# One product for two variances, one convolution tap per slot, and a new deal of sort steps in a one-core audio tower

## The chip, the core and the metric

The kernel runs as one program on one core of a Trainium2 chip. The metric is device time in microseconds of a whole execution. Five engines work side by side, each with an instruction queue of its own: TensorE (PE in the profile, its weight loads are PEld), VectorE (DVE), ScalarE (ACT), GpSimd (POOL) and SyncE (SP, which here only issues DMA). They wait for one another by semaphores that the kernel sets by hand.

## What is computed

The input is 16 sequences of 750 steps and 64 channels. Three layers follow one another:

```python
y = conv1d(x, w_eff, taps=16)                       # 735 positions x 64 channels
h = y + rnn_block(layernorm(y))                     # 2 recurrent layers of width 128
#   per layer: h_t = tanh(A h_(t-1) + B x_t + b);  x = layernorm(x + C h + D x)
out = h + moe(layernorm(h))
#   graph attention over 262144 edges (segment max, exp, segment sums by destination),
#   layernorm of its result, best 2 of 4 experts, gelu MLPs of the experts mixed by a softmax
```

There are four layer norms ahead of the graph part: norm 0 on the convolution, norms 1 and 2 behind the two recurrent layers, norm 3 on h. The mean is folded into the weights ahead of each, so a norm needs the mean of the squares (a matrix product with a matrix of 1/64 or 1/128), an inverse root of it, a spread of the root over the partitions and a multiplication.

## The kernel before

**Stages.** (1) A pipeline over 46 chunks of 16 time steps (16 steps x 16 sequences = 256 columns). It makes the convolution, both recurrences, the four norms and, for each chunk, the rows of the node table that the graph part reads. (2) Beside it VectorE sorts the 262144 edge keys and then searches in them. (3) GpSimd gathers node rows edge by edge in a loop of 67 rounds, while TensorE and ScalarE work out the experts. (4) A tail merges the results.

**Loops and slots.** Stage 1 is written out for i = -3 to 53 (called loop i here) and j = 0 to 15 (slot j). `AHEAD` says which chunk a stage works on in loop i: `conv` is on chunk i+3, layer 0 on chunk i, layer 1 on chunk i-3, the node rows (`gat`) on chunk i-8. So chunk 45 of the convolution is made in loop 42, the last step of layer 0 in loop 45, that of layer 1 in loop 48, and the last node rows in loop 53. In each slot TensorE first makes the next step of each layer (`step`, L1630, 16 columns, needs the tanh of ScalarE, L736), then what `others(i, j)` deals to the slot: mixed products in slots 0 to 2, the four variance products (`variance`, L1684, weights of 32 columns) in slots 3 to 6, spreads of the roots (`spread`, L1703) in slots 6, 7, 11 and 12, the eight taps of the convolution (`convolved`, L1717) in slots 9 to 15 with two taps in slot 15, inputs, node rows (L1745) and the output (L1730). A slot below 10 with a step and nothing else gets one product of zeros (`fill`, L1623), and slot 8 gets three more in some loops.

**VectorE in a loop.** `seeds` (L1268, L1270) reads the four variances from bank 2 and starts the inverse root; it stood in slot 7. The first tap of the next convolution writes the same bank and waits for the first of the two seed instructions. The iterations of the root are twelve dependent instructions on GpSimd (L623 to L631) until the loop in which the sort ends, and on VectorE (`roots`) afterwards. `normed` (slots 8, 9, 13, 14) multiplies, the sum h (L1321) stands in slot 0.

**The sort on VectorE.** `plan()` deals sort steps ("v", one instruction over 1024 or 2048 columns) to the slots by `QUOTA`, leaves slots empty where TensorE turns the keys ("t", four transposes, L1582), and goes on with search steps by `SEARCH_QUOTA`. Before loop 5 (8 x 16 slots from the start) each slot got one sort step whatever the quota says; from there on a loop has room for 12. The sort ended in loop 27. The sort has 349 such steps from loop -3 on.

**GpSimd behind the sort.** For each of 8 searches it issues 23 small gathers (`windows`, L657), which need VectorE's line numbers (L1006). Then come 92 scatters of a column of the node rows (`start_of`, L665), two for each chunk, each pair waiting for that chunk's rows (L784), one gather more, and the loop of stage 3 (L687, L691).

## Time and profile before

| what | us |
|---|---|
| median of 3 runs | 2808.74 |
| lowest and highest | 2801.10 and 2810.82 |
| the profiled execution | 2815.61 |
| its span (first to last instruction) | 2813.9 |
| first gather of stage 3 starts at | 1231.54 |
| from there to the end of the span | 1582.33 |

Busy shares of the span are 64% for TensorE, 53% for VectorE, 29% for ScalarE and 65% for GpSimd, but the stages differ: TensorE is busy all the time from 0.3 ms to 1.1 ms and idle at the end, and GpSimd issues without a break from 1.23 ms to 2.61 ms. The mean granted clock of TensorE is 0.677 of full speed: full (2.4 GHz) from 0.25 ms to 1.07 ms, half (1.2 GHz) or changing before and after that. All times below are microseconds from the start of the span of this execution.

### The profile page before, as it was taken

To read this page: it belongs to the slowest core of one execution; us is meant where nothing else is said; L and a number is where in the kernel's file an instruction comes from. 1 tells how busy PE (TensorE), PEld (TensorE's weight loads), DVE (VectorE), ACT (ScalarE), POOL (GpSimd) and SP (SyncE) were. 2 spreads that over 40 slices of the span, in tenths; PEclk is the share of its full clock that TensorE was granted. 3 is DMA by queue.
4 is the path that set the end of the run, shared out by engine and by line. 5 is a ranking of instruction groups with operands and counts; after the bars stand their busy time and mean duration, and the time that the engine had idled before them with its cause. 6 is when DMAs were issued, how large, how long until landed. Compare 5 with 4: busy or idle time off the path is not lost.

```text
span 2813.9 us, 31574 instructions
## 1 busy us (share of the span) xinstructions
PE 1800.2 (64%) x8122; PEld 1334.3 (47%) x8122; DVE 1484.6 (53%) x4244; ACT 818.4 (29%) x2506; POOL 1835.4 (65%) x1821
## 2 busy tenths in 40 slices
PE   1589999999999999947777777776777000000000
PEld 1467777777777777624545445454545000000000
DVE  7997777777656554343333333333333333333487
ACT  0124555555444443313233332323333000000000
POOL 1775545555375567357777777777777777777783
PEclk9688999999999996755555555555555555555555
DMA  5090000000100000011111111111111111111421
GB/s 141 41 396 1 2 2 2 3 2 2 36 14 11 11 15 3 3 19 31 30 34 31 33 31 34 31 31 34 31 33 31 23 20 19 19 18 19 155 71 24
DMA packets 123359, 104.52 MB, mean 37 GB/s; under 512 B 72868, under 2 KB 111871, under 8 KB 118015
## 3 DMA queue, kind: packets, MB, share of 16 engines
q1 hardware_dynamic: 69919, 72.80, 8.0%
q0 software_dynamic: 46288, 16.47, 6.0%
q10 hardware_dynamic: 7056, 14.02, 1.4%
q8 instruction: 53, 0.87, 0.1%
q14 instruction: 43, 0.35, 0.0%
HBM read 41.52 MB, written 61.57 MB: 37 GB/s over the span
## 4 chain that ended last, share of the span: by engine, by line
PE 34%; POOL 30%; issue 15%; DVE 14%; DMA 5%; ACT 1%; POOLq 0%; DVEq 0%; ACTq 0%; SPq 0%
POOL gathered L691 23%; PE bank L1630 10%; PE bank L1717 6%; DMA gathered<-node_rows,ix_st 5%; POOL ends L701 4%; PE bank L1703 4%; PE bank L1684 3%; DVE keys_a L899 3%; DVE keys_b L899 3%; POOL gathered L687 3%; PE bank L1623 2%; PE bank L1662 2%; PE bank L1582 1%; PE bank L1671 1%; PE bank L1643 1%
## 5 line engine op out<-in xcount | busy, mean ns | idle before, releaser
L691 POOL DMA_INDIRECT gathered<-node_rows,ix_st x938 | 903.0, 963 | 300.2 <-issue 283.4
L736 ACT ACTIVATE ring<-bank,cols 128x16 f32<-128x16 f32 x1472 | 366.7, 274 | 552.2 <-PE bank L1630 523.5
L1630 PEld LDWEIGHTS bank<-ring,params 128*128 128x128 f32 x2940 | 449.5, 201 | 112.9 <-ACT ring L736 62.2
L1359 DVE TENSOR_TENSOR sc_e<-gathered,fil 128x32 f32<-128x32 f32 x134 | 28.8, 215 | 787.6 <-DMA gathered<-node_rows,ix_st 787.6
L1630 PE MATMUL bank<-ring,params 128*128 128x16 f32 x2940 | 429.4, 257 | 2.6 <-ACT ring L736 2.2
L1805 PE MATMUL bank<-XT,params 128*128 x368 | 217.4, 694 | 153.3 <-ACT area L811 153.3
L1819 PE MATMUL bank<-ident,lane_mg 128*128 128x128 f32 x8 | 2.1, 441 | 428.9 <-DVE lane_mg L1402 428.9
L657 POOL DMA_INDIRECT area<-keys,line x184 | 185.8, 1010 | 136.8 <-DVE line L1006 82.8
L1810 PE MATMUL bank<-params,area 128*128 128x64 f32 x736 | 253.2, 448 | 29.5 <-ACT area L811 29.5
L623 POOL TENSOR_TENSOR ring<-ring 128x256 f32<-128x256 f32 x87 | 86.5, 994 | 278.6 <-DVE ring L1270 274.1
L1717 PE MATMUL bank<-XT,wr 128*128 128x256 f32 x736 | 245.5, 432 | 33.0 <-DVE ring L1268 28.3
L1812 PE MATMUL bank<-params,ones 1*128 1x64 f32 x736 | 252.2, 444 | 0.0
L1810 PEld LDWEIGHTS bank<-params,area 128*128 128x128 f32 x736 | 184.3, 311 | 100.3 <-issue 62.5
L1805 PEld LDWEIGHTS bank<-XT,params 128*128 128x128 f32 x368 | 94.4, 317 | 252.8 <-ACT area L811 252.8
L1819 PEld LDWEIGHTS bank<-ident,lane_mg 128*128 128x128 f32 x8 | 1.8, 327 | 429.1 <-DVE lane_mg L1402 429.1
L1812 PEld LDWEIGHTS bank<-params,ones 1*128 1x128 f32 x736 | 183.1, 308 | 43.4
L793 ACT ACTIVATE pex<-arg 128x64 f32<-128x64 f32 x134 | 34.2, 255 | 498.6 <-DVE arg L1370 498.4
L687 POOL DMA_INDIRECT gathered<-node_rows,ix_st x134 | 134.7, 1006 | 41.0 <-issue 41.0
L1703 PE MATMUL bank<-ring,select 128*128 128x256 f32 x368 | 135.6, 454 | 40.1 <-POOL ring L631 28.2
L665 POOL DMA_INDIRECT starts<-rows,place x92 | 92.4, 1004 | 90.8 <-ACT rows L784 65.2
L701 POOL DMA_INDIRECT ends<-states,place x92 | 123.7, 1345 | 35.3 <-issue 27.7
L1717 PEld LDWEIGHTS bank<-XT,wr 128*128 128x128 f32 x736 | 123.7, 202 | 40.7 <-issue 35.0
(384 smaller groups left out, 3339.3 us busy)
## 6 DMA issues: line engine op xcount, KB each, us to landing
states<-lane_src SPq DMA_DIRECT2D x24, 1024.0 KB, 25.4
gathered<-node_rows,ix_st POOLq DMA_INDIRECT x1072
states<-dump SPq DMA_DIRECT2D x136, 96.0 KB, 1.9
experts_out<-area ACTq DMA_DIRECT2D x47, 256.0 KB
XT<-experts_out SPq DMA_DIRECT2D x3, 2944.0 KB, 10.2
starts<-lane_src SPq DMA_DIRECT2D x4, 1024.0 KB, 7.1
area<-keys,line POOLq DMA_INDIRECT x184, 2.3
area<-experts_out SPq DMA_DIRECT2D x1, 2944.0 KB, 23.9
```

The source lines that it names most:

```text
L657: pool.indirect_dma_start(win[:, k % 4, n, :], None, keys_lines, bass.IndirectOffsetOnAxis(ap=line[:, k, n:n + 1], axis=0))\
L687: pool.indirect_dma_start(G[:, k, 0, :], None, table, bass.IndirectOffsetOnAxis(ap=ix_st[:, k, 0:1], axis=0), bounds_check=last_node, oob_ ...
L691: pool.indirect_dma_start(G[:, k, u, :], None, table, bass.IndirectOffsetOnAxis(ap=ix_st[:, k, u:u + 1], axis=0))\
L701: pool.indirect_dma_start(ends[:, b, :], None, states_d, bass.IndirectOffsetOnAxis(ap=place[:, 1, b:b + 1], axis=0), bounds_check=last_pla ...
L736: act.activation(hs[l][:, c % 3, j * B:(j + 1) * B], bank[STEP_BANK[l][c % 2]][:, j * B:(j + 1) * B], ACT.Tanh, bias=cols[:, B_B + l:B_B + ...
L899: did(dve.tensor_tensor(out=o, in0=a, in1=b, op=op))
L1630: mm(bank[STEP_BANK[l][c % 2]][:, j * B:(j + 1) * B], aw[:, l, :], before_, start=False, stop=True, skip_group_check=True)\
L1703: mm(to, select[:, k, :], nw[:, 3, :], start=True, stop=True).then_inc(s_rb[k], 1)
L1717: last = mm(bank[2][:, 0:W], wr[:, tap, :], XT[:, c * W + 2 * tap * B:c * W + 2 * tap * B + W], start=(tap == 0), stop=(tap == TAPS // 2 - 1))
L1805: mm(bank[e][:, 0:W], w1s[:, e, :], XT[:, ds(c * W, W)], start=True, stop=True).then_inc(s_hidp, 1)
L1810: mm(bank[4 + q][:, e * C:(e + 1) * C], hid[:, e, q * P:(q + 1) * P], w2s[:, e, :], start=True, stop=False)
L1812: last = mm(bank[4 + q][:, e * C:(e + 1) * C], ones[0:1, :], b2row[:, e * C:(e + 1) * C], start=False, stop=True)
```

## The change

1. The squares of norm 3 (computed from partitions 64 to 127) are written to partitions 0 to 63 of the buffer that holds norm 0's squares in partitions 64 to 127, and one product with 64 columns of weights (`mean_pair`) gives both variances. It stands in slot 3. The variances of norms 1 and 2 move to slots 4 and 5, so slot 6 keeps one spread alone. The rows of bank 2 that belong to a norm are renumbered (`QUARTER`).
2. The seeds move from slot 7 to slot 6. Norm 3's multiplication moves from slot 14 to 13.
3. Taps: one in each of slots 8 to 15.
4. The quota of a full loop is 13 sort steps in place of 12. The first three loops get 6 each (`FILLING_QUOTA`) in place of 16, and loops 0 to 4 get 13 in place of 16.
5. `fill` is for slots below 8, with the three more in slot 7. From slot 8 on, a slot that has a step and nothing else gets one product of zeros into the convolution's bank (`idle_tap`). This happens only when the convolution is over, in loops 43 to 48.

The sort now ends in loop 29 in place of 27.

```diff
-        QUOTA = [1, 1, 1, 1, 1, 1, 1, 0, 0, 1, 1, 1, 1, 0, 0, 1]
-        SEARCH_QUOTA = [1, 0, 0, 0, 0, 1, 1, 0, 0, 1, 1, 1, 1, 0, 0, 1]
-        SEARCH_SLOTS = (0, 5, 6, 9, 11, 12, 15)
+        def pairs(i):
+
+            return min(max(i + AHEAD["v0"] + 1, 0), NCH + AHEAD["v0"] - AHEAD["v3"])
+        QUOTA = [1, 1, 1, 1, 1, 1, 0, 1, 0, 1, 1, 1, 1, 0, 1, 1]
+        FILLING_QUOTA = [0, 1, 1, 0, 0, 1, 0, 0, 0, 0, 1, 0, 1, 0, 0, 1]
+        SEARCH_QUOTA = [1, 0, 0, 0, 0, 1, 0, 1, 0, 1, 1, 1, 1, 0, 1, 1]
+        SEARCH_SLOTS = (0, 5, 7, 9, 11, 12, 14)
...
-                    quota = QUOTA if sorted_in is None else SEARCH_QUOTA
+                    quota = FILLING_QUOTA if at < 3 * STEPS else QUOTA if sorted_in is None else SEARCH_QUOTA
                     if kind in "vl":
-                        room = 3 * quota[at % STEPS] if at >= 8 * STEPS else 3
+                        room = 3 * quota[at % STEPS]
...
+            def squared_half(k, i, to, of):
+                if pairs(i - 1):
+                    act.wait_ge(s_var[0], pairs(i - 1))
+                act.activation(to, of, ACT.Square).then_inc(s_sq[k], 1)
...
-                            squared(0, c, bank[2][:, 0:W])
+                            squared_half(0, i, sq[C:P, 0, :], bank[2][C:P, 0:W])
...
-                            squared(3, c, XT[:, c * W:(c + 1) * W])
+                            squared_half(3, i, sq[0:C, 0, :], XT[C:P, c * W:(c + 1) * W])
...
-                    if j == 7 and i in NEWTON:
+                    if j == 6 and i in NEWTON:
                         seeds(i)
-                    if j in (8, 9, 13, 14):
-                        normed({8: 1, 9: 0, 13: 2, 14: 3}[j], i)
+                    for k in {8: (1,), 9: (0,), 13: (2, 3)}.get(j, ()):
+                        normed(k, i)
...
+            def idle_tap(i):
+
+                pe.wait_ge(s_seed, 2 * (i + 3) - 1)
+                mm(bank[2][:, 0:W], mean128[:, :], zeros[:, :], start=True, stop=True)
...
+            def variance_pair(i):
+                if pairs(i) == pairs(i - 1):
+                    return 0
+                for k in (0, 3):
+                    if through(f"v{k}", i):
+                        pe.wait_ge(s_sq[k], through(f"v{k}", i))
+                bank_2(i)
+                if i > NEWTON[0]:
+                    pe.wait_ge(s_seed, 2 * (i + 2) - 1)
+                mm(bank[2][0:64, W:2 * W], mean_pair[:, :, :].rearrange("p k n -> p (k n)"), sq[:, 0, :],
+                   start=True, stop=True).then_inc(s_var[0], 1)
                 return 1
...
-            TAPS_AT = {9: (0,), 10: (1,), 11: (2,), 12: (3,), 13: (4,), 14: (5,), 15: (6, 7)}
+            TAPS_AT = {8 + tap: (tap,) for tap in range(TAPS // 2)}
...
-                    return variance(0, i, mean64)
+                    return variance_pair(i)
                 if j == 4:
-                    return variance(3, i, mean64)
+                    return variance(1, i, mean128)
                 if j == 5:
-                    return variance(1, i, mean128)
+                    return variance(2, i, mean128)
                 if j == 6:
-                    return variance(2, i, mean128) + spread(1, i)
+                    return spread(1, i)
                 if j == 7:
                     return spread(0, i)
-                if j == 8:
-                    return 0
...
-                    if steps and j < 10:
-                        fill((not more) + (3 if j == 8 and (i < 9 or i % 8 == 0 or i > SORTED_IN and i % 2) else 0), i)
+                    if steps and j < 8:
+                        fill((not more) + (3 if j == 7 and (i < 9 or i % 8 == 0 or i > SORTED_IN and i % 2) else 0), i)
+                    if steps and j >= 8 and not more:
+                        idle_tap(i)
```

**TensorE, a loop in the middle of the sort, slots 4 to 9 before.** "x2" are the steps of the two layers; `mean` is a variance, `select` a spread, `zeros` a product of zeros, `wr` a tap.

```order
L1684 MATMUL bank<-ring,mean 32x256
L1630 MATMUL bank<-ring,params 128x16 x2
L1684 MATMUL bank<-ring,mean 32x256
L1630 MATMUL bank<-ring,params 128x16 x2
L1684 MATMUL bank<-ring,mean 32x256
L1703 MATMUL bank<-ring,select 128x256
L1630 MATMUL bank<-ring,params 128x16 x2
L1703 MATMUL bank<-ring,select 128x256
L1630 MATMUL bank<-ring,params 128x16 x2
L1623 MATMUL bank<-zeros,mean 128x256
L1630 MATMUL bank<-ring,params 128x16 x2
L1717 MATMUL bank<-XT,wr 128x256
```

The same stretch of the changed kernel, slots 3 to 8 (its own line numbers: L1721 is the pair, L1709 a variance, L1740 a spread, L1754 a tap, L1654 the steps):

```order
L1721 MATMUL bank<-ring,mean_pair 64x256
L1654 MATMUL bank<-ring,params 128x16 x2
L1709 MATMUL bank<-ring,mean 32x256
L1654 MATMUL bank<-ring,params 128x16 x2
L1709 MATMUL bank<-ring,mean 32x256
L1654 MATMUL bank<-ring,params 128x16 x2
L1740 MATMUL bank<-ring,select 128x256
L1654 MATMUL bank<-ring,params 128x16 x2
L1740 MATMUL bank<-ring,select 128x256
L1654 MATMUL bank<-ring,params 128x16 x2
L1754 MATMUL bank<-XT,wr 128x256
```

One of four variances and the product of zeros are gone; the slot that held a variance and a spread holds a spread; the tap comes a slot earlier.

**VectorE, from the seeds of loop -2 to those of loop -1, before.** L899 are sort steps, L1268 and L1270 the seeds.

```order
L1268 TENSOR_SCALAR ring<-bank 128x256
L1270 TENSOR_SCALAR ring<-ring 128x256
L899 TENSOR_TENSOR keys_b<-keys_a 128x128x8
L899 TENSOR_TENSOR keys_a<-keys_b 128x256x4 x2
L899 TENSOR_TENSOR keys_b<-keys_a 128x512x2 x2
L899 TENSOR_TENSOR keys_a<-keys_b 128x1024 x2
L899 TENSOR_TENSOR keys_b<-keys_a 128x32x32 x2
L899 TENSOR_TENSOR keys_a<-keys_b 128x64x16 x2
L899 TENSOR_TENSOR keys_b<-keys_a 128x128x8 x2
L899 TENSOR_TENSOR keys_a<-keys_b 128x256x4 x2
L899 TENSOR_TENSOR keys_b<-keys_a 128x512x2
L1268 TENSOR_SCALAR ring<-bank 128x256
```

The same in the changed kernel (L916 the sort steps, L1287 and L1289 the seeds):

```order
L1287 TENSOR_SCALAR ring<-bank 128x256
L1289 TENSOR_SCALAR ring<-ring 128x256
L916 TENSOR_TENSOR keys_a<-keys_b 128x512x2
L916 TENSOR_TENSOR keys_b<-keys_a 128x1024 x2
L916 TENSOR_TENSOR keys_a<-keys_b 128x128x8 x2
L916 TENSOR_TENSOR keys_b<-keys_a 128x256x4
L1287 TENSOR_SCALAR ring<-bank 128x256
```

Sixteen sort steps between two seeds have become six.

**TensorE, loop 44, slots 9 to 15 before,** when the convolution is over:

```order
L1623 MATMUL bank<-zeros,mean 128x256
L1630 MATMUL bank<-ring,params 128x16 x2
L1645 MATMUL bank<-ring,params 128x256
L1745 MATMUL bank<-wg,XT 128x24 x2
L1630 MATMUL bank<-ring,params 128x16 x2
L1643 MATMUL bank<-ring,bd 128x256
L1703 MATMUL bank<-ring,select 128x256
L1630 MATMUL bank<-ring,params 128x16 x2
L1703 MATMUL bank<-ring,select 128x256
L1630 MATMUL bank<-ring,params 128x16 x6
L1730 MATMUL bank<-ring,outw 128x256
```

And of the changed kernel, from the second spread (L1740) on; L1647 is `idle_tap`, L1767 the output:

```order
L1740 MATMUL bank<-ring,select 128x256
L1654 MATMUL bank<-ring,params 128x16 x2
L1647 MATMUL bank<-zeros,mean 128x256
L1654 MATMUL bank<-ring,params 128x16 x2
L1647 MATMUL bank<-zeros,mean 128x256
L1654 MATMUL bank<-ring,params 128x16 x2
L1767 MATMUL bank<-ring,outw 128x256
```

The two bare slots now hold a product of zeros each.

## Rows read from the trace of the kernel before

**Rows 1.** The page, chain of work that ended last: shares by engine

```profile
PE 34%; POOL 30%; issue 15%; DVE 14%; DMA 5%; ACT 1%; POOLq 0%; DVEq 0%; ACTq 0%; SPq 0%
```

**Rows 2.** GpSimd ahead of stage 3: timeline (start, us, instruction, idle before), one line's waits

```profile
1017.60 0.94 POOL L657 DMA_INDIRECT area<-keys,line  x1 [11.17 <-DVE line L1006]
...
1046.68 1.02 POOL L665 DMA_INDIRECT starts<-rows,place  x1 [0.30 <-issue]
...
1231.54 1.02 POOL L687 DMA_INDIRECT gathered<-node_rows,ix_st  x1 [0.48 <-issue]
...
L665 POOL DMA_INDIRECT starts<-rows,place x92: 977/982/1319, 1046.7 to 1228.6; - x92
  ACT rows L784: 65.2, 8
```

**Rows 3.** Timeline of ScalarE in loop 19: tanh pairs, one pair a slot

```profile
540.16 0.50 ACT L736 ACTIVATE ring<-bank,cols 128x16 f32<-128x16 f32 x2 [1.24 <-PE bank L1630]
...
545.81 0.50 ACT L736 ACTIVATE ring<-bank,cols 128x16 f32<-128x16 f32 x2 [0.23 <-PE bank L1630]
546.91 0.50 ACT L736 ACTIVATE ring<-bank,cols 128x16 f32<-128x16 f32 x2 [0.60 <-PE bank L1630]
548.44 0.50 ACT L736 ACTIVATE ring<-bank,cols 128x16 f32<-128x16 f32 x2 [1.03 <-PE bank L1630]
...
549.32 0.50 ACT L736 ACTIVATE ring<-bank,cols 128x16 f32<-128x16 f32 x2
...
558.33 0.50 ACT L736 ACTIVATE ring<-bank,cols 128x16 f32<-128x16 f32 x2 [0.38 <-PE bank L1630]
560.07 0.50 ACT L736 ACTIVATE ring<-bank,cols 128x16 f32<-128x16 f32 x2 [1.24 <-PE bank L1630]
```

**Rows 4.** Timeline of VectorE in the filling: sort steps and seeds

```profile
48.88 2.36 DVE L899 TENSOR_TENSOR keys_a<-keys_b 128x1024 f32<-128x1024 f32 x2
...
76.37 0.42 DVE L1268 TENSOR_SCALAR ring<-bank 128x256 f32<-128x256 f32 x1
...
100.47 0.42 DVE L1268 TENSOR_SCALAR ring<-bank 128x256 f32<-128x256 f32 x1
```

**Rows 5.** Timeline of GpSimd: last root instruction of loop -2, and one of loop 22

```profile
94.25 1.57 POOL L631 TENSOR_TENSOR ring<-ring 128x256 f32<-128x256 f32 x1
...
643.59 0.73 POOL L631 TENSOR_TENSOR ring<-ring 128x256 f32<-128x256 f32 x1
```

**Rows 6.** Stretches: us, busy PE, PEld, DVE, ACT, POOL (instructions), granted clock, DMA

```profile
303.33:750.27 446.94, 446.56 (x2696) 351.85 (x2695) 328.92 (x372) 238.60 (x888) 224.31 (x233) 1.00 0.03 7
750.27:1052.98 302.71, 302.52 (x2006) 240.03 (x2005) 173.75 (x437) 145.35 (x561) 190.73 (x189) 1.00 0.07 13
```

**Rows 7.** Stretches from seeds to seeds: loops 12 and 3

```profile
400.52:421.42 20.90, 20.90 (x125) 16.60 (x124) 19.55 (x20) 11.35 (x45) 13.39 (x12) 1.00 0.01 2
...
197.54:221.80 24.26, 22.08 (x113) 17.85 (x113) 23.89 (x20) 10.07 (x38) 17.76 (x12) 0.85 0.42 170
```

**Rows 8.** Stretches in loop 5: ahead of a fall of the clock, and after it

```profile
236.68:240.09 3.41, 2.31 (x14) 1.34 (x12) 3.38 (x3) 1.46 (x6) 3.20 (x3) 1.00 0.00 0
240.09:250.33 10.24, 7.78 (x26) 6.33 (x27) 5.16 (x7) 2.61 (x8) 6.31 (x10) 0.50 0.01 2
```

**Rows 9.** Stretches of the draining: loop 43, 44 to 46, 47 and 48, 49 to 53; loop 44

```profile
1052.98:1072.95 19.97, 19.83 (x109) 15.79 (x109) 7.88 (x20) 10.48 (x40) 15.21 (x16) 0.91 0.04 4
1072.95:1156.06 83.11, 82.10 (x277) 62.13 (x278) 32.64 (x73) 27.18 (x98) 58.20 (x58) 0.54 0.03 3
1156.06:1191.40 35.34, 33.88 (x141) 25.23 (x142) 13.75 (x36) 11.05 (x40) 3.93 (x4) 0.78 0.02 3
1191.40:1228.56 37.16, 17.54 (x48) 9.48 (x47) 24.36 (x63) 4.47 (x14) 9.07 (x9) 0.56 0.04 6
...
1072.95:1104.39 31.44, 31.44 (x103) 24.32 (x104) 12.50 (x27) 10.64 (x39) 24.13 (x25) 0.50 0.03 3
```

**Rows 10.** Stretch of loop 43 just ahead of the fall of the clock at 1069.5 us

```profile
1066.11:1069.52 3.41, 3.38 (x22) 2.78 (x21) 0.29 (x1) 1.32 (x6) 2.72 (x3) 1.00 0.05 7
```

More of the change, by code:

```diff
@@ L169, in audio_tower_program @@
         mean64 = sb("mean64", [P, P])
+        mean_pair = sb("mean_pair", [P, 2, 32])
         mean128 = sb("mean128", [P, P])
@@ L288, in audio_tower_program @@
         s_sq = [sem(f"square{k}_ready") for k in range(4)]
-        s_var = [sem(f"variance{k}_ready") for k in range(4)]
+        s_var = [sem(f"variance{k}_ready") for k in range(3)]
         s_z = [sem(f"centred{l}_kept") for l in range(2)]
@@ L371, in audio_tower_program @@
         ZEROED = (HEADS + ST) * 16
-        CONSTS = 13
+        CONSTS = 17
+        QUARTER = (0, 2, 3, 1)
         block = ctx.enter_context(nc.Block())
@@ L583, in _ @@
             link.did(pool.memset(mean64[:, :], 0.0))
+            link.did(pool.memset(mean_pair[:, :, :], 0.0))
+            link.did(pool.memset(sq[0:C, 0, :], 0.0))
             link.did(pool.memset(padbig[:, :], 0.0))
@@ L586, in _ @@
             link.link(pool.memset(mean64[C:P, :], 1.0 / C))
+            link.link(pool.memset(mean_pair[C:P, 0, :], 1.0 / C))
+            link.link(pool.memset(mean_pair[0:C, 1, :], 1.0 / C))
             link.link(pool.affine_select(out=ident[:, :], in_=ident[:, :], compare_op=ALU.not_equal, fill=1.0,
@@ L1259, in seeds @@
             def seeds(i):
-                for k in range(4):
+                if pairs(i):
+                    dve.wait_ge(s_var[0], pairs(i))
+                for k in (1, 2):
                     if through(f"v{k}", i):
@@ L1683, in variance @@
                     pe.wait_ge(s_seed, 2 * (i + 2) - 1)
-                mm(bank[2][32 * k:32 * k + 32, W:2 * W], sums[:, 0:32], sq[:, k, :], start=True, stop=True)\
-                    .then_inc(s_var[k], 1)
+                q = 32 * QUARTER[k]
+                mm(bank[2][q:q + 32, W:2 * W], sums[:, 0:32], sq[:, k, :], start=True, stop=True).then_inc(s_var[k], 1)
+                return 1
+            def variance_pair(i):
[9 more added lines that the diff above has]
+                   start=True, stop=True).then_inc(s_var[0], 1)
                 return 1
```

4 lines of the change are left out of this document (2 added, 2 removed).

## The prediction

> **What bounds the kernel now.** I read the page's chain by engine first [rows 1]: TensorE holds 34%, GpSimd 30%, so stages 1 and 3 follow one another. The timeline of GpSimd shows where they meet [rows 2]: the first gather of stage 3 starts at 1231.54, and the rest, 1582.33, holds nothing that the change touches. The whole question is thus when that first gather starts. In the same rows GpSimd gets its last line numbers at 1017.60, needs 29.08 for 23 gathers (to 1046.68), and then 184.86 for the 92 starts and what follows. 65.2 of these are waits for node rows, so the starts without waits need 119.7. Today node rows bind, and behind them is the queue of GpSimd, only 65 us away.
>
> The tanh pairs of ScalarE give the length of each slot [rows 3]. Loop 19 lasts 19.91. An ordinary slot takes 0.88 (548.44 to 549.32), one with a variance 1.10 (545.81 to 546.91), slot 6 with variance and spread 1.53 (546.91 to 548.44), slot 15 with two taps and the output 1.74 (558.33 to 560.07). TensorE sets this: it was busy for 446.56 of 446.94 in loops 8 to 28, and for 302.52 of 302.71 in loops 29 to 42 [rows 6]. Before loop 8 VectorE bounds: 23.89 busy in 24.26 between two seeds of loop 3 [rows 7].
>
> **Slots.** Slot 6 keeps a spread, as ordinary slots hold one product: 1.53 to 0.88, -0.65. Slot 15 loses one tap of two: -0.43, what 256 columns more make of an ordinary slot (1.74 less 1.31). Slot 8 has a tap in place of a product of zeros: 0. A loop on TensorE then takes 19.91 - 1.08 = 18.84. No row shows a product with 64 columns of weights; I take 1.10 for its slot, as with 32 columns, since the stream is the same 256 columns. Its bounds are 0.88 (ordinary) and 1.53 (the dearest slot with a variance); over 46 loops these are 10 us less and 20 more.
>
> The row shows 0.22 more for a slot with a narrow product than for one with a product of 128 columns. The Trainium skill, "TensorEngine Tiling (Array Packing)", section Tiling Modes, says that a change of the tiling mode drains TensorE; 64 columns would be such a change too, so by it the pair stays at 1.10 and the sum as it is, while without it the pair would go to 0.88 and the sum 10 us lower.
>
> **Filling.** Sort steps take 1.18 each (2.36 for two) [rows 4]. The seeds of loop -2 (76.37) stand behind 9 steps in place of 23: 14 x 1.18 = 16.5 earlier. From these seeds to the last root instruction 19.5 pass (76.37 to 94.25 + 1.57) [rows 4, 5], and to the next seeds 24.1 [rows 4]. The twelve root instructions take 0.73 each where VectorE leaves them alone and 1.57 where it doesn't [rows 5], so 8.8 to 18.8. With 6 steps between seeds 10 x 1.18 = 11.8 would go; but the roots stay as a chain, of which 5 go at least. I take 9.4 between these. Loop 0 starts 26 earlier, bounds 21 and 28.
>
> **Loops 0 to 7.** They took 197.66 (105.67 to 303.33). A loop with 12 sort steps kept VectorE busy for 19.55 of 20.90, one with 16 for 23.89 [rows 7]: 1.09 a step, against 1.18 in the filling. With 13 steps VectorE needs 19.55 + 1.14 and the gaps of 0.37 of loop 3 = 21.1. Eight such loops: 169, -28.7. TensorE with its burst of three products (1.3) needs 20.1 and is just hidden.
>
> **Loops 8 to 28.** TensorE needs 18.84, and some 0.5 for each turn of keys and 1.3 for a burst; but VectorE needs 21.1 in every loop with 13 steps. Here the bound changes sides: the saving of 1.08 shows only where VectorE has less to do (turns, merged norms). I take 20.9 on average against 21.28 now (446.94 / 21): -8.5. Bounds: -23 (all of 21 x 1.08) and +4 (21.5 in each). The wait would be that of the first tap, in slot 8, for the seeds in slot 6, which stand behind a sort step; behind that tap on TensorE's queue are both recurrences, so it is paid in full.
>
> A root instruction of GpSimd took 1.57 beside sort steps and 0.73 in a loop with few [rows 5]. The Trainium skill, "SBUF — State Buffer", Summary, has both engines share a pair of ports that one holds for a whole instruction while the other stands still. By this the 13th step could cost a further 0.84 beside itself in each of 21 loops: 18 later. The two stretches of rows 7, where four steps more cost 4.34 in all, speak against it.
>
> **Loops 29 to 42.** No sort step is left to bound; TensorE does. 14 x 1.08 = 15.1; four products of searches move in, one burst out: -14.6 (from 302.71 to 288) [rows 6]. Loop 43 then starts at 1052.98 - 26 - 28.7 - 8.5 - 14.6 = 975.
>
> **Draining.** Now loops 43 to 53 take 175.6 (1052.98 to 1228.56), and from loop 44 on the granted clock is 0.50 to 0.56, with 0.78 in loops 47 and 48 [rows 9]. A loop with a busy TensorE takes 31.44 at half clock [rows 9] against 19.97. The new products of zeros fill the bare slots. If they keep the clock, loops 43 to 45 take 54 (3 x 18), 46 to 48 42, and 49 to 53 36 as now: 132 in all, and the last rows come at 1107. If they don't, 175.6 less 3 x 1.7 = 170, at 1145.
>
> **Where GpSimd takes over.** The last line numbers come in slot 13 of loop 42, about 971. Then 29.1 for the gathers and 119.7 for the starts: first gather at 1120. Rows at 1107 are ahead of the starts that use them, so the 65.2 of waits vanish, but not the full 120 of stage 1 reach the end. Gain: 1231.5 - 1120 = 111.7. Against the profiled 2815.6 that is 2703.9; as the median (2808.7) is 6.9 lower, up to 7 us less would also be no surprise. If the draining stays slow, 1145 + 2 takes the place of 1120, some 15 to 27 later.
>
> **The clock.** This sum asks that TensorE stays at full clock (2.4 GHz) from loop 8 on. That hangs on the idle stretches that the change opens. In loop 5 a stretch with 2.31 busy of 3.41 stood ahead of 10.24 at 0.50 [rows 8], which is 1.2 GHz; the clock also fell at 1069.5 behind a stretch with 3.38 busy of 3.41 [rows 10], where few wide products stood, so busy time alone doesn't tell it. With 18.84 of work in 21.1, TensorE idles 2.3 in each loop of 13 steps in one place, slot 8, next to slots that are anyway thin. Today these loops idle 0.4 in all [rows 6]. Bursts stand only in loops up to 8, 16 and 24. I count five places where a wait of 1 to 2.3 meets thin slots or a turn (about loops 11, 13, 19, 22 and 26) and one in the draining. A fall costs at least the 10.24 of rows 8 times 0.36 (1 - 19.97 / 31.44) = 3.7, at most one whole loop, 11.5; I take 6, nearer to the row of a fall. Six falls: 36. Forecast 2703.9 + 36 = **2740**.
>
> **Rivals.** A, the clean sum: the clock holds, 2704, or 2694 with the lower bounds. For it speaks that VectorE's slack can be dealt over several small waits; against it that the seeds are one point. B, the forecast, 2715 to 2770. C, longer falls: without a burst the clock needs half a dozen loops in all to return, 6 to 9 loops at 31.44 in place of 21.1, 62 to 93: 2770 to 2797. D, **slower than before**: the first wait in slot 8 of loop 10, 19 or so takes the clock, and only the next burst (loops 16, 24) or the odd loops behind the sort give it back. 16 loops x 10.3 = 165, less 111.7: 2869. It decides at 111.7 / 10.3 = 11 loops at half clock; more than these and the change loses. For it: in loop 44 the clock did not come back under a busy TensorE [rows 9]. Against it: in loop 5 it came back within some 10 us [rows 8]. E: the same mechanism at about 11 loops, no difference. F, that the change doesn't do what it says in the draining (products of zeros too few, the clock falls), is 15 to 27 on top of any of these and counted in B.
>
> **How the numbers follow.** A 0.20, B (with F) 0.47, C 0.15, E 0.05, D 0.13. The range leaves out most of D and the outer ends of A: 2693 to 2800. This kernel's measurement can tell 0.3%, 8.4 us, from no change; by the cases above faster by more than that is 0.82, within it 0.05, slower 0.13.
>
> **What would show it.** Right: loops of about 18.8 to 20.5 behind the sort and of 21 in it; in full loops the first tap waits for VectorE's seeds; first gather between 1120 and 1160; hardly any wait of the starts for node rows. A's mark is a granted clock of 1.00 in every stretch from 0.25 ms to the last output, B's a few dips of 10 to 20 us, D's whole loops of 31. The forecast is wrong if loop 43 starts later than 1030, or if the pair's slot is over 1.3, or if VectorE needs over 22 in a loop with 13 steps.

## The result, and the profile after

| | before | changed |
|---|---|---|
| median of 12 runs, us | 2810.34 | 2805.28 |
| lowest and highest | 2801.10 and 2814.71 | 2771.05 and 2852.65 |
| profiled execution: span | 2813.9 | 2850.9 |
| first gather of stage 3 | 1231.54 | 1268.35 |
| loop 43 starts | 1052.98 | 1110.49 |

The forecast was 2740, with a range of 2693 to 2800. The measured 2805.28 lies outside, and the gain, 5.1, is a fraction of the forecast one, 69. The changed kernel's runs spread over 82 us where those of before spread over 14; the ratio to before, 0.9907 with the interval [0.9885, 0.993], leaves out the runs over 1.5% above its fastest, while the profile fell on one of the long ones (2852.65).

The chain of work by engine has hardly changed (the page, changed kernel), against [rows 1]:

```profile
PE 31%; POOL 31%; issue 16%; DVE 15%; DMA 6%; ACT 1%; POOLq 0%; DVEq 0%; SPq 0%
```

What has changed is the clock. The page's line of the granted clock, in 40 slices of the span (9 is full, 5 is half), of the kernel before and then of the changed kernel:

```profile
PEclk9688999999999996755555555555555555555555
PEclk9899989957757999765555555555555555555555
```

Before, it is at full clock from slice 5 to slice 15. Now it sags in slices 9 to 13, between 0.57 and 0.93 ms. GpSimd ahead of stage 3, to be read against [rows 2] (timeline: start, us, instruction, idle before; then the group of the starts):

```profile
1108.92 0.94 POOL L669 DMA_INDIRECT area<-keys,line  x1 [9.33 <-DVE line L1023]
...
1138.21 1.02 POOL L677 DMA_INDIRECT starts<-rows,place  x1 [0.30 <-issue]
...
1268.35 1.02 POOL L699 DMA_INDIRECT gathered<-node_rows,ix_st  x1 [0.31 <-issue]
```

```profile
L677 POOL DMA_INDIRECT starts<-rows,place x92 | 93.2, 1014 | 35.5 <-issue 26.8 <-ACT rows L801 8.7
```

The wait for node rows is down from 65.2 to 8.7, and the queue of GpSimd binds, as forecast. But its last line numbers come at 1108.9, not at 971. So time was lost in stage 1 ahead of those line numbers.

The slots are as forecast. The tanh pairs of ScalarE in loop 15 of the changed kernel, against [rows 3] (slot 3 from the first to the second row, slot 4 to the third, slot 6 from the fourth to the fifth; the last two enclose slot 15):

```profile
413.31 0.44 ACT L748 ACTIVATE ring<-bank,cols 128x16 f32<-128x16 f32 x2
414.37 0.50 ACT L748 ACTIVATE ring<-bank,cols 128x16 f32<-128x16 f32 x2 [0.25 <-PE bank L1654]
415.46 0.50 ACT L748 ACTIVATE ring<-bank,cols 128x16 f32<-128x16 f32 x2 [0.23 <-PE bank L1654]
416.56 0.50 ACT L748 ACTIVATE ring<-bank,cols 128x16 f32<-128x16 f32 x2 [0.60 <-PE bank L1654]
417.44 0.50 ACT L748 ACTIVATE ring<-bank,cols 128x16 f32<-128x16 f32 x2 [0.38 <-PE bank L1654]
...
427.33 0.50 ACT L748 ACTIVATE ring<-bank,cols 128x16 f32<-128x16 f32 x2 [0.38 <-PE bank L1654]
428.64 0.50 ACT L748 ACTIVATE ring<-bank,cols 128x16 f32<-128x16 f32 x2 [0.81 <-PE bank L1654]
```

The pair takes 1.06, a variance 1.09, slot 6 0.88, slot 15 1.31. VectorE between the seeds of loops 15 and 16, then a whole loop at full clock (25) and one at half clock (23), by stretches (us; busy PE, PEld, DVE, ACT, POOL with instructions; granted clock, DMA), against [rows 7, 9]:

```profile
417.62:438.86 21.24, 21.13 (x125) 17.09 (x124) 20.91 (x21) 11.47 (x45) 16.12 (x12) 1.00 0.01 2
...
659.07:677.94 18.87, 18.87 (x114) 15.14 (x113) 18.51 (x21) 10.49 (x41) 9.60 (x8) 1.00 0.00 1
590.12:628.92 38.80, 38.80 (x129) 30.38 (x130) 13.58 (x16) 13.08 (x45) 11.93 (x12) 0.50 0.01 1
```

A loop with 13 sort steps takes 21.24 (forecast 21.1), a loop that TensorE sets 18.87 (forecast 18.84). A loop with turns of keys at half clock takes 38.80, though. How such a stretch begins is seen in loop 13. TensorE in slot 8 (timeline), and VectorE at the same time:

```profile
363.35 0.51 PE L1654 MATMUL bank<-ring,params 128*128 128x16 f32 x4
365.52 0.67 PE L1754 MATMUL bank<-XT,wr 128*128 128x256 f32 x2 [1.65 <-DVE ring L1287]
```

```profile
362.57 1.21 DVE L950 TENSOR_TENSOR keys_b<-keys_a 128x1024 f32<-128x1024 f32 x1
363.81 1.22 DVE L947 TENSOR_TENSOR keys_a<-keys_b 128x1024 f32<-128x1024 f32 x1
364.96 0.42 DVE L1287 TENSOR_SCALAR ring<-bank 128x256 f32<-128x256 f32 x1
```

The first tap waits 1.65 us for the seeds (L1287), which stand behind sort steps. Stretches around it:

```profile
362.70:366.11 3.41, 1.76 (x13) 1.59 (x12) 3.34 (x5) 1.73 (x6) 0.33 (x1) 1.00 0.02 5
366.11:390.00 23.89, 23.89 (x79) 18.68 (x78) 10.15 (x11) 6.04 (x22) 11.40 (x12) 0.51 0.01 1
```

TensorE is busy for 1.76 of 3.41, and then 23.9 us stand at half clock (1.2 GHz), although it is busy all that time. Before the other falls stand waits of the same kind, in slot 8 of loops 19, 22 and 29 for seeds and in slot 6 of loop 26 for keys (timeline of TensorE):

```profile
502.31 0.67 PE L1754 MATMUL bank<-XT,wr 128*128 128x256 f32 x2 [1.98 <-DVE ring L1287]
...
570.88 0.88 PE L1754 MATMUL bank<-XT,wr 128*128 128x256 f32 x2 [1.55 <-DVE ring L1287]
...
687.25 1.11 PE L1601 MATMUL bank<-ident,keys_b 128*128 128x128 f32 x4 [1.71 <-DVE keys_b L921]
...
778.14 0.67 PE L1754 MATMUL bank<-XT,wr 128*128 128x256 f32 x2 [1.78 <-DVE ring L1287]
```

A sixth wait of this kind, 1.71 us in slot 5 of loop 11, took no clock in this profile:

```profile
319.67 0.66 PE L1601 MATMUL bank<-ident,keys_b 128*128 128x128 f32 x4 [1.71 <-DVE keys_b L921]
```

### The profile page after: what moved, and what is told of

Same layout as the page of the kernel before. It is cut to its first block, busy times and chain, and to the rows that moved or that the text cites. A ratio compares the mean times of both kernels' runs of the same rounds, so it can differ in the third digit from the quotient of the medians.

```text
span 2850.9 us, 31273 instructions
## 1 busy us (share of the span) xinstructions
PE 1860.0 (65%) x7966; PEld 1383.6 (49%) x7966; DVE 1484.8 (52%) x4220; ACT 831.0 (29%) x2506; POOL 1888.3 (66%) x1849
## 4 chain that ended last, share of the span: by engine, by line
PE 31%; POOL 31%; issue 16%; DVE 15%; DMA 6%; ACT 1%; POOLq 0%; DVEq 0%; SPq 0%
POOL gathered L703 22%; PE bank L1654 9%; PE bank L1754 6%; DMA gathered<-node_rows,ix_st 5%; POOL ends L713 4%; PE bank L1740 4%; POOL gathered L699 2%; DVE keys_a L916 2%; DVE keys_b L916 2%; PE bank L1686 1%; PE bank L1709 1%; PE bank L1601 1%; PE bank L1667 1%; PE bank L1642 1%; PE bank L1782 1%
## 5 line engine op out<-in xcount | busy, mean ns | idle before, releaser
L1654 PEld LDWEIGHTS bank<-ring,params 128*128 128x128 f32 x2940 | 485.0, 217 | 126.0 <-ACT ring L748 63.0
L1654 PE MATMUL bank<-ring,params 128*128 128x16 f32 x2940 | 463.9, 270 | 0.0
L1754 PE MATMUL bank<-XT,wr 128*128 128x256 f32 x736 | 287.1, 482 | 15.8 <-DVE ring L1287 11.2
L635 POOL TENSOR_TENSOR ring<-ring 128x256 f32<-128x256 f32 x93 | 118.7, 1276 | 260.8 <-DVE ring L1289 255.9
L1740 PE MATMUL bank<-ring,select 128*128 128x256 f32 x368 | 146.8, 487 | 36.7 <-POOL ring L643 21.0
L1754 PEld LDWEIGHTS bank<-XT,wr 128*128 128x128 f32 x736 | 135.0, 225 | 20.3 <-issue 17.0
L828 ACT ACTIVATE area<-bank,params 128x256 f32<-128x256 f32 x184 | 87.2, 474 | 181.6 <-PE bank L1842 181.1
```

The costliest lines, as they stand in the source:

```text
L635: roots_by.link(pool.tensor_tensor(out=X2, in0=X1, in1=X1, op=ALU.mult))
L1654: mm(bank[STEP_BANK[l][c % 2]][:, j * B:(j + 1) * B], aw[:, l, :], before_, start=False, stop=True, skip_group_check=True)\
L1740: mm(to, select[:, k, :], nw[:, 3, :], start=True, stop=True).then_inc(s_rb[k], 1)
L1754: last = mm(bank[2][:, 0:W], wr[:, tap, :], XT[:, c * W + 2 * tap * B:c * W + 2 * tap * B + W], start=(tap == 0), stop=(tap == TAPS // 2 - 1))
```

## The experiments

The theory: each wait of TensorE for VectorE can take the clock, and a lost clock stays lost for up to three loops. The first rival: VectorE or GpSimd's queue holds the end and the clock only follows. The second: the thinned slots lose the clock by themselves. Ratios are to the kernel before, run beside each; unless said otherwise a version is the changed kernel with the one edit shown.

**1. Three extra products in slot 7 of each loop up to the end of the sort.**

```diff
-fill((not more) + (3 if j == 7 and (i < 9 or i % 8 == 0 or i > SORTED_IN and i % 2) else 0), i)
+fill((not more) + (3 if j == 7 and (i <= SORTED_IN or i % 8 == 0 or i > SORTED_IN and i % 2) else 0), i)
```

> The changed kernel with its three extra products of zeros in slot 7 of every loop up to the end of the sort, not only up to loop 8 and in loops 16 and 24. Theory 1 (clock): in the profiled run of the changed kernel TensorE stood at half clock for some 283 us between 250 and 1110 us, which cost about 140; with the extra products the clock comes back within a loop, so loop 43 starts at 990 to 1010 (1110 there) and the time is 2715 to 2740. Theory 2 (VectorE or the queue of GpSimd holds the end, the clock only follows): loop 43 stays near 1110 and the time near 2800 or above, since three products a loop add 1.3 us each.

Measured: 2741.54, ratio 0.9763 [0.9736, 0.9789]; loop 43 starts at 993.1, 117 earlier. More work on TensorE made the kernel 64 us shorter than the changed one. Loop 43 came within the expected 990 to 1010, and the time 1.5 above the expected 2715 to 2740. That leaves the clock; the first rival is out.

**2. Twelve sort steps in a loop in place of 13.**

```diff
-QUOTA = [1, 1, 1, 1, 1, 1, 0, 1, 0, 1, 1, 1, 1, 0, 1, 1]
+QUOTA = [1, 1, 1, 1, 1, 1, 0, 1, 0, 1, 1, 1, 1, 0, 0, 1]
```

> The changed kernel with 12 sort steps in a full loop in place of 13 (slot 14 has none). Theory 1a (the clock falls because TensorE waits for VectorE's thirteenth step): the wait of the first tap goes, the granted clock stays at 1.00 from 0.25 ms to loop 43, time 2700 to 2730. Theory 1b (the clock falls because the loop itself has become thin: less work in the slots, whatever VectorE does): falls stay as they are, time 2780 to 2830.

Measured: 2767.43, 0.9847 [0.9815, 0.9878]. Loops 8 to 29 and then 30 to 42 of its profile (stretches):

```profile
243.07:692.86 449.79, 446.82 (x2706) 356.10 (x2705) 352.01 (x369) 255.13 (x935) 287.33 (x269) 1.00 0.01 2
692.86:968.77 275.91, 273.11 (x1804) 218.89 (x1802) 176.37 (x370) 136.93 (x523) 152.40 (x145) 0.98 0.08 18
```

The slots are just as thin, and the clock holds through the sort: thin slots alone don't lose it there, so the second rival is out, and the wait behind the thirteenth step is what starts the falls. Behind the sort one fall of 13.7 us is left, in loop 38. The time missed its expectation of 2700 to 2730 for a reason that I had left out. Loop 43 starts early, at 968.8, but the sort ends later, so the last line numbers reach GpSimd late, in loop 45 in place of 42, and GpSimd waits for them (its timeline):

```profile
1024.53 0.94 POOL L669 DMA_INDIRECT area<-keys,line  x1 [15.05 <-DVE line L1023]
```

The 13th step is thus worth its place for the search, and its wait does the harm.

**3. The extra products ahead of the first tap in slot 8, in every loop.**

```diff
+if steps and j == 8:
+    fill(3, i)
 more += others(i, j)
...
-fill((not more) + (3 if j == 7 and (i < 9 or ...) else 0), i)
+fill((not more) + 0, i)
```

> The changed kernel with its extra products taken from slot 7 and put into slot 8 of every loop, three of them ahead of the first tap, where TensorE waits for the seeds. Theory 1 (an idle wait in slot 8 costs the clock): the wait is filled, the clock stays at 1.00 in stage 1 and the time is 2705 to 2735, not more than the version with the products in slot 7. Rival (the falls start at the turns of keys or in the thin slots 3 to 7): falls stay in number but are short, 2740 to 2780.

Measured: 2744.86, 0.9764 [0.9734, 0.9793]. That is above the expected 2705 to 2735 and within the rival's 2740 to 2780, but the rival's falls aren't there either: from 250 to 1002 us the profile has one fall, of 6.8 us in loop 32. Loops 8 to 28 and then 29 to 42 of this version, and the same of experiment 1 (stretches):

```profile
250.48:702.31 451.83, 450.60 (x2704) 361.34 (x2703) 348.91 (x366) 244.99 (x896) 265.63 (x254) 1.00 0.01 2
702.31:1002.53 300.22, 299.30 (x2024) 241.82 (x2023) 182.79 (x418) 146.93 (x560) 170.46 (x167) 0.99 0.09 18
...
248.14:701.22 453.08, 450.92 (x2704) 361.56 (x2703) 350.19 (x367) 244.99 (x896) 266.89 (x255) 1.00 0.01 2
701.22:993.14 291.92, 291.20 (x1994) 234.85 (x1993) 182.55 (x418) 146.86 (x561) 171.83 (x167) 0.99 0.09 18
```

In the sort the two places are within 1.3 us of each other. Behind it this version puts the products into every loop, experiment 1 mostly into every second, and that accounts for most of the 8.3 more. So the comparison of the two medians doesn't tell the places apart, and the two profiles show no difference between them in the sort.

**4. The old dealing in the filling.**

```diff
-quota = FILLING_QUOTA if at < 3 * STEPS else QUOTA if sorted_in is None else SEARCH_QUOTA
+quota = QUOTA if sorted_in is None else SEARCH_QUOTA
...
-room = 3 * quota[at % STEPS]
+room = 3 * quota[at % STEPS] if at >= 8 * STEPS else 3
```

> The changed kernel with the old dealing in the filling: one sort step in each slot before loop 5. Theory: loop 0 starts 20 to 26 us later (about 103 in place of 80), loops 0 to 4 take 3 to 4 us more each, and the sort ends two loops earlier, so loop 43 moves by 20 to 35 and the time with it, plus or minus the clock's own scatter. Rival (the sort is all that counts, steps left out in the filling must be made later): loop 43 moves by less than 10.

Measured: 2816.86, 1.0005 [0.9975, 1.0036], a spread of 2795 to 2848. Loop 0 starts at 106.6 in place of 80.2, as expected, but the effect on the time is lost in the clock: in its profile the falls were fewer, and loop 43 came at 1049.3, earlier than with the new filling. It had been expected 20 to 35 later. The starts waited 88.0 us for node rows. This run says what loop 0 gains, not what the end does.

**5. Three extra products in loops 13, 19, 22, 26 and 29 only.**

```diff
-(3 if j == 7 and (i < 9 or i % 8 == 0 or i > SORTED_IN and i % 2) else 0)
+(3 if j == 7 and (i < 9 or i % 8 == 0 or i in (13, 19, 22, 26, 29) or i > SORTED_IN and i % 2) else 0)
```

> The changed kernel with the three extra products in slot 7 also in loops 13, 19, 22, 26 and 29 only, the loops in whose slot 6 or 8 the clock fell in its profile. Theory 1a: these waits alone take the clock, five bursts hold it, loop 43 starts at 975 to 990 and the time is 2715 to 2735. Rival 1b (the thin loops fall anyway, at another wait): other loops fall in their place (15, 18, 21, 28), 2750 to 2800.

Measured: 2733.52, 0.9723 [0.9695, 0.9751]. Five bursts (three extra products each) at the five waits take back 72 us of the changed kernel's median. From 325 to 721 us the clock does not fall; one fall of 24 us is left in loop 30, behind a wait of only 0.50 us for VectorE in slot 6, and one of 58 us in loops 43 to 45. In loop 26 the burst stands in slot 7, behind the turn that waits in slot 6. The wait is as long as before and the clock holds all the same (timeline of TensorE):

```profile
636.81 0.66 PE L1601 MATMUL bank<-ident,keys_b 128*128 128x128 f32 x4 [1.71 <-DVE keys_b L921]
```

This is one case, and loop 11 of the changed kernel shows that such a wait doesn't take the clock each time.

**6. One extra product in place of three in loops 9 to 29.**

```diff
-(3 if j == 7 and (i < 9 or i % 8 == 0 or i > SORTED_IN and i % 2) else 0)
+((3 if i < 9 or i % 8 == 0 or i > SORTED_IN and i % 2 else i <= SORTED_IN) if j == 7 else 0)
```

> The version with extra products in slot 7 of every loop to the end of the sort (2741.5, loop 43 at 993), but with one in place of three where the changed kernel had none (loops 9 to 29 except 16 and 24). Theory 1a (TensorE's wait for the seeds ahead of the first tap takes the clock, a product ahead of it shortens the empty stretch): one is nearly enough, and each loop is 0.87 shorter where TensorE binds, so 17 loops give up to 15: 2728 to 2738 if the clock holds, 2745 to 2775 if one product is too little. Rival (the number of columns in a loop counts, not the place): one product is a third of the cure, falls come back, 2760 to 2790.

Measured: 2729.26, 0.9712 [0.9695, 0.9728]; its profile has full clock without a break from 220 to 1059 us. It is the changed kernel with a sound clock, and so the measure for the forecast's sum. Its waits are shorter, too: the extra product fills part of them. That ahead of the first tap in loop 19 measures 1.18 in place of 1.98, that of the turn in loop 26 1.38 in place of 1.71 (timeline of TensorE):

```profile
492.16 0.67 PE L1754 MATMUL bank<-XT,wr 128*128 128x256 f32 x2 [1.18 <-DVE ring L1287]
...
637.36 0.66 PE L1601 MATMUL bank<-ident,keys_b 128*128 128x128 f32 x4 [1.38 <-DVE keys_b L921]
```

In all versions the extra products of the sort's loops stand in slots 6 to 8, so no run tells whether it is their place or their number that counts. The five groups of loops in which the changed kernel's clock fell (13 and 14; 19; 22 to 24; 26 and 27; 29 to 32), then loops 33 to 42, in the changed kernel:

```profile
355.13:409.45 54.32, 52.67 (x256) 41.68 (x255) 31.64 (x34) 24.57 (x87) 28.71 (x29) 0.78 0.01 2
...
491.53:520.31 28.78, 26.80 (x124) 21.11 (x123) 20.07 (x20) 11.66 (x42) 18.23 (x17) 0.76 0.01 2
560.60:659.07 98.47, 96.92 (x376) 75.70 (x375) 49.64 (x53) 36.60 (x129) 37.06 (x41) 0.62 0.01 1
677.94:749.12 71.18, 69.47 (x260) 54.26 (x259) 31.84 (x35) 25.58 (x89) 24.09 (x29) 0.59 0.00 1
767.62:904.26 136.64, 134.86 (x556) 104.39 (x555) 55.07 (x115) 44.60 (x160) 31.86 (x31) 0.59 0.08 21
904.26:1110.49 206.23, 206.23 (x1434) 166.46 (x1433) 128.76 (x304) 104.86 (x401) 141.86 (x139) 1.00 0.08 12
```

The same loops of the version with one extra product:

```profile
355.91:398.89 42.98, 42.20 (x260) 33.94 (x259) 31.21 (x34) 24.20 (x88) 29.30 (x28) 1.00 0.01 2
481.82:503.69 21.87, 20.69 (x126) 16.68 (x125) 19.64 (x20) 11.41 (x43) 16.59 (x15) 1.00 0.01 2
544.84:609.17 64.33, 63.00 (x380) 50.14 (x379) 51.91 (x53) 35.08 (x128) 42.66 (x40) 1.00 0.01 2
628.47:672.66 44.19, 42.81 (x264) 34.08 (x263) 32.45 (x35) 24.48 (x88) 26.10 (x29) 1.00 0.00 1
691.60:775.82 84.22, 82.59 (x558) 66.41 (x557) 54.70 (x115) 41.94 (x161) 31.07 (x29) 1.00 0.12 33
775.82:982.03 206.21, 206.21 (x1434) 166.45 (x1433) 128.52 (x304) 104.86 (x400) 142.35 (x140) 1.00 0.08 13
```

Where the clock holds in both, the same loops take 206.23 and 206.21. Where it falls, the five groups take 11.3, 6.9, 34.1, 27.0 and 52.4 longer, 131.8 in all; between these two profiles loop 43 moves by 128.5 and the span by 132.9. The 3.3 by which the groups exceed the shift of loop 43 stand in the loops between, where the version with the extra product is the slower one. The falls explain the whole shift of loop 43.

**7. The same as 1, without the products of zeros in the draining.**

```diff
-                    if steps and j >= 8 and not more:
-                        idle_tap(i)
```

> The version with three extra products in slot 7 of every loop to the end of the sort, without the products of zeros in the slots from 8 on of loops 43 to 48. Theory (GpSimd's starts bind behind its last line numbers): the draining gets slower, 130 to 145 from loop 43 to the end of loop 48 in place of 117, the starts wait 15 to 30 for rows in place of 8.7, and the time is 2750 to 2765. Rival (the draining is hidden whole behind GpSimd): within 3 us of 2741.5.

Measured: 2764.41, 0.9838 [0.9825, 0.9851], 22.9 above experiment 1. Loops 43 to 48 take 143.7 in place of 117.4, and the starts wait for rows (group of the starts):

```profile
L677 POOL DMA_INDIRECT starts<-rows,place x92 | 92.4, 1004 | 62.4 <-ACT rows L801 36.2 <-issue 26.2
```

The wait is above the expected 15 to 30, the time within its range. So the draining is only just hidden behind GpSimd's queue, and `idle_tap` is worth 23 on top of experiment 1.

**8. The kernel before with the new dealing in the filling alone.**

```diff
+FILLING_QUOTA = [0, 1, 1, 0, 0, 1, 0, 0, 0, 0, 1, 0, 1, 0, 0, 1]
...
-quota = QUOTA if sorted_in is None else SEARCH_QUOTA
+quota = FILLING_QUOTA if at < 3 * STEPS else QUOTA if sorted_in is None else SEARCH_QUOTA
...
-room = 3 * quota[at % STEPS] if at >= 8 * STEPS else 3
+room = 3 * quota[at % STEPS]
```

> The kernel before with the new dealing in the filling alone (six sort steps in each of the first three loops, the quota of 12 from loop 0 on), all else as before. Theory: loop 0 starts at 80 in place of 106 and the first loops take 21 in place of 24; in return the sort ends two to three loops later. Loop 43 starts 40 to 50 earlier, 1003 to 1013; the last line numbers come in loops 43 or 44, about 1035 to 1060, and with 29 + 120 behind them the first gather is at 1185 to 1209: 2768 to 2792. Rival (more loops fall to half clock, as slots are emptier): no gain, 2800 to 2815.

Measured: 2807.48, 0.9984 [0.9971, 0.9996]. The clock is sound and loop 43 starts at 990.4, 62.6 earlier. Nearly nothing reaches the end, for another reason than the clock (timeline of GpSimd):

```profile
1067.54 0.94 POOL L658 DMA_INDIRECT area<-keys,line  x1 [29.12 <-DVE line L1007]
...
1218.50 1.02 POOL L688 DMA_INDIRECT gathered<-node_rows,ix_st  x1 [0.30 <-issue]
```

The last line numbers come 50 later than before (1017.6 [rows 2]), and 150.96 on GpSimd stand behind them. The steps left out in the filling push back the search. Without the 13th step the new filling pays next to nothing; whether it pays with it, under a sound clock, no run shows, as experiment 4 was blurred by its falls. I had expected 2768 to 2792, since I put those line numbers at 1035 to 1060.

**9. As 6, with one product of zeros more in slot 6.**

```diff
-if j == 7 else 0), i)
+if j == 7 else j == 6), i)
```

> The version with one extra product in slot 7 (2729.3, loop 43 at 982), with one product of zeros more in slot 6, which gives back two thirds of what moving the variance out of slot 6 took from TensorE. Theory (behind loop 28 TensorE binds, in the sort VectorE does): loops 29 to 42 take 14 x 0.43 = 6 more, those of the sort 2 to 4 more in all, 2735 to 2742. Rival (the emptied slot is worth nothing, VectorE and the queue of GpSimd hold the end): 2726 to 2731.

Measured: 2738.16, 0.9745 [0.9718, 0.9772], 8.9 above experiment 6. In the profiles loop 43 starts 10.6 later and loops 29 to 42 take 295.8 in place of 290.4. So the emptied slot 6 shows in the two profiles; the intervals of the two medians' ratios overlap.

**10. The kernel before with a 13th sort step, in slot 14.**

```diff
-QUOTA = [1, 1, 1, 1, 1, 1, 1, 0, 0, 1, 1, 1, 1, 0, 0, 1]
+QUOTA = [1, 1, 1, 1, 1, 1, 1, 0, 0, 1, 1, 1, 1, 0, 1, 1]
```

> The kernel before with 13 sort steps in a full loop (one more in slot 14), nothing else. Theory 1a (any wait of TensorE for seeds behind the thirteenth step takes the clock, with the old slots too): the granted clock, at 1.00 from 250 to 1070 in the kernel before, falls two to five times in loops 8 to 26, and the time is 2815 to 2860. Rival 1b (only the thinner slots of the change are open to it): the clock holds, the sort ends a loop earlier, and the time is within 6 us of the kernel before, since its end hangs on node rows.

Measured: 2830.6, 1.0064 [1.0043, 1.0085]. The clock, sound in the kernel before, falls twice, in loops 13 and 16, and the first gather comes 10.9 later. TensorE ahead of the first fall (timeline), and loop 13 (stretch):

```profile
418.54 1.12 PE L1582 MATMUL bank<-ident,keys_a 128*128 128x128 f32 x4 [1.30 <-DVE keys_a L904]
```

```profile
410.85:437.09 26.24, 24.93 (x134) 19.29 (x133) 18.39 (x19) 12.13 (x44) 16.19 (x17) 0.87 0.01 2
```

With the old slots it was a turn that waited, for keys, and in loop 16 again (1.29). So it is not the seeds in particular, and thin slots are not needed for a fall. But both falls lasted 6.8 us, against 13.7 to 112.6 in the changed kernel. They cost little, some 6 us together by the 0.47 worked out below. Loop 43 starts at 1062.9, 9.9 later than before, and the starts, which wait for node rows here too (101.2 in place of the 65.2 of [rows 2]), follow it. Whether it is the fuller slots that brought the clock back so soon no run shows.

**11. As 6, with two products of zeros in each bare slot of the draining, and three more in slot 7 of loops 44, 46 and 48.**

```diff
-(3 if i < 9 or i % 8 == 0 or i > SORTED_IN and i % 2 else i <= SORTED_IN)
+(3 if i < 9 or i % 8 == 0 or i > SORTED_IN and (i % 2 or i > 42) else i <= SORTED_IN)
...
-                        idle_tap(i)
+                        for _ in range(2):
+                            idle_tap(i)
```

> The version with one extra product in slot 7, with two products of zeros in place of one in each bare slot from 8 on in loops 43 to 48, and three more in slot 7 of loops 44, 46 and 48 too. Theory (what spreads the runs of 2718 to 2733 is a fall of the clock in loops 43 to 45, which makes the starts wait for rows): the runs close up at 2717 to 2724, and the clock holds from 0.22 ms to the end of loop 45. Rival (the spread comes from the sort's loops): median and spread stay, 2725 to 2735.

Measured: 2726.2, 0.9708 [0.9683, 0.9734], runs from 2724 to 2740, where 2717 to 2724 had been expected. The draining is at full clock, and still the scatter is there: in this profile a fall of 17 us stands in loop 29, which has one extra product. So one product does not hold the clock in every execution, and the scatter does not come from the draining alone.

**12. The changed kernel again.** No edit.

> The changed kernel itself, unaltered, for a second profile of it, since its runs lie between 2771 and 2853. Theory (each wait for the seeds in slot 8, or at a turn of keys, takes the clock or not, by chance, and a lost clock stays lost until the next extra products): the profile shows falls at loops out of 13, 19, 22, 26 and 29 again, but not the same ones or not as long, and loop 43 starts at 1110 less half of the half-clock time that is missing: (time - 2850.9) equals the difference of the half-clock stretches before loop 44 times 0.5, within 10. Rival (something else makes the long runs long, with the falls the same): the falls are as in the first profile and the time differs.

Measured: 2805.99 (2787 to 2860), 0.9948 [0.9925, 0.9971]. Its profiled run, 2846.23, has falls in the same five places and one in loop 11. Loops 22 to 24 and 29 to 31 of it (stretches):

```profile
574.79:673.26 98.47, 96.91 (x376) 75.70 (x375) 49.64 (x53) 36.51 (x128) 37.08 (x41) 0.62 0.01 1
...
781.70:870.08 88.38, 86.62 (x416) 67.92 (x415) 43.14 (x87) 32.60 (x121) 14.86 (x14) 0.69 0.09 28
```

The first repeats the first profile to the hundredth; in the second the clock came back after 54.6 us at half clock, not after 112.6. Half clock ahead of loop 43 is 27.3 us less in all, loop 43 starts 12.8 earlier, about half of it, and the time differs by 6.4; the rest is lost again behind the first gather, where this run took 1588.3 and the first 1582.5. That is within the expected 10 of half the difference. In both profiles the same five waits took the clock, and only loop 11 differs. How long it stays away differs from run to run, for a reason that no run shows.

Nor do the bursts alone bring it back. In the first profile it returned in loops 14, 19, 24, 27 and 32, of which only 24 and 32 hold extra products, and those of loop 31 passed without effect. In the second it returned in loop 30, ahead of those of loop 31.

**13. As 6, with three extra products in loops 29 and 44.**

```diff
-(3 if i < 9 or i % 8 == 0 or i > SORTED_IN and i % 2 else i <= SORTED_IN)
+(3 if i < 9 or i % 8 == 0 or i in (29, 44) or i > SORTED_IN and i % 2 else i <= SORTED_IN)
```

> The version with one extra product in slot 7 (2729.3), with three in loops 29 and 44, where single falls were left in two of its relatives. Theory: falls at loop 29 and in loop 44 are what spreads that version's runs; median 2722 to 2728 and the highest under 2735. Rival (one product is marginal in all loops alike): median 2727 to 2735, highest above 2738.

Measured: 2723.47 (2714 to 2733), 0.968 [0.9658, 0.9702], as the theory expected. This is the fastest version and beats both kernels, though its interval overlaps those of 6 and 11.

## Why the prediction was wrong, by its own steps

| step | forecast | changed kernel's profile | one extra product (6) |
|---|---|---|---|
| loop 0 starts | 79.6 | 80.2 | 80.2 |
| loop 8 starts | 249 | 248.1 | 248.2 |
| loop 29 starts | 687 | 767.6 | 691.6 |
| loop 43 starts | 975 | 1110.5 | 982.0 |
| last line numbers | 971 | 1108.9 | 980.5 |
| from there to the first gather | 148.8 | 159.4 | 151.3 |
| first gather | 1120 | 1268.4 | 1131.8 |

**Slots, filling, loops 0 to 7:** right to about a microsecond. The pair's 1.06 is close to the 1.10 taken. The Trainium skill, "TensorEngine Tiling (Array Packing)", Tiling Modes, says that a change of the tiling mode drains TensorE; whether a drain is the reason no run here shows.

**Thirteen steps on VectorE:** right (21.24 against 21.1). VectorE was busy for 20.91 in that loop against 19.55 in one of 12 steps [rows 7], so the 13th step cost 1.36, above the 1.14 taken. By "SBUF — State Buffer", Summary, of the Trainium skill, GpSimd and VectorE can block each other; the forecast's estimate from that, 0.84 more, would make the step 1.98, and the trace stays well below it.

**GpSimd takes over:** right; with a sound clock only 0.3 us of waits for node rows are left of the 65.2. The clean sum, 2704, stands 25 below the median of experiment 6. That version's profiled run (2719.7) is 16 above the sum, of which 12 lie ahead of the first gather and 4 behind it.

**Loops 8 to 42 and the draining:** with a sound clock (6) loops 8 to 28 take 443.5 against 438.4 forecast, the extra products among them, and loops 29 to 42 290.4 against 288. Loops 43 to 48 take 101.2 there against 96; in the changed kernel the clock falls once more among them, for 37.5 us, and they take 117.4.

**The clock:** here the prediction failed. Its places were right: the forecast named a wait in slot 8 or a turn at about loops 11, 13, 19, 22 and 26, and the falls stand at 13, 19, 22, 26 and 29, with loop 11 in the second profile. The term of the sum that was mis-sized is "I take 6, nearer to the row of a fall". The falls cost 6.9 to 52.4, on average 26. The profiled run is among the longest; at the medians the changed kernel stands 76 above experiment 6, where the sum had 36 for its falls. Of the 65 by which the forecast missed, about 40 are thus the falls and 25 the clean sum. Two steps were behind the small price. First, the length: I took the 10.24 us of [rows 8] for a fall, but that row is from a loop with a burst, and from the old slots. In the changed kernel TensorE stayed at 1.2 GHz for 14 to 113 us, fully busy (38.80 of 38.80 in loop 23). The row that said so, loop 44 at half clock with 31.44 busy of 31.44 [rows 9], stood in my own argument for rival D. Second, the price: 1 - 19.97 / 31.44 = 0.36 compares with a loop without taps, which is thinner. Like with like, loop 31 takes 41.24 at half clock against 21.80 in experiment 6. Of 283 us at half clock ahead of loop 43, 131.8 are lost, 0.47 each. The Trainium skill, "TensorE: Matmul & The Clock Gate", Terms, puts the penalty at throttled time times one minus the ratio, so 0.5; the trace nearly agrees.

A typical run lies between. Each run lists its mean granted clock: 0.672 in that of 2771.05 and 0.652 in that of 2852.65, with core spans of 2769.3 and 2850.9. Half-clock time is twice the span times one minus the clock: 1816.7 and 1984.2. The difference, 167.5, at 0.47 gives 79 us of the 81.6 between the two. So the clock accounts for the changed kernel's scatter as well.

**The rivals.** By the number it was E, no difference, which had 0.05: at the median the two kernels are 5.1 apart. By the mechanism it was C and D, a clock lost for whole loops. Their price was too low: they took 10.3 us for each loop at half clock, but loop 31 lost 19.4 (41.24 less 21.80). By an estimate from that, with the clean gain of 111.7, the change loses from 6 such loops on, not from 11, and the first profile has some 7 loops' worth. In the longest runs the changed kernel is indeed slower than before. D was also wrong in that only bursts give the clock back. I gave C, D and E 0.33 together, too little for a kernel whose clean gain of 112 hung on waits that came in five places.

## What to carry to other kernels

Where TensorE is the bound and its slots have been thinned, a wait of 1.5 us may cost far more than 1.5 us: price it by the loops that pass until the clock is back, and look for a row of a busy stretch that did not recover. When work is moved from TensorE to VectorE, try work that nobody waits for near the places where TensorE will wait; here one product of zeros a loop took back 76 us of the median, though single falls were left in some runs. Earlier work at the front of a pipeline is worth nothing if it is paid for by a later hand-over to the engine that comes next: follow the last hand-over, not the last loop.

## What the runs showed of the hardware

TensorE at 1.2 GHz and busy all the time did not return to 2.4 GHz for up to 112.6 us. The longest fall of the changed kernel (stretch):

```profile
779.40:892.10 112.70, 112.70 (x407) 86.39 (x406) 39.90 (x94) 32.83 (x116) 24.37 (x24) 0.50 0.09 24
```

Six waits of 1.55 to 1.98 us for VectorE stood in the loops of the sort. Five took the clock in both profiles of the changed kernel and the sixth, in loop 11, in the second alone. With one product of 256 columns more in each loop the same six waits measured 0.68 to 1.38 us, and the profile of experiment 6 has full clock for 840 us; in that of experiment 11, with the same products in the sort, the clock still fell for 17 us in loop 29. The same wait in loop 29 of the changed kernel cost 54.6 us at half clock in one profile and 112.6 in the other.
